# Adaptive convolution and mixture of experts on one core: taps on their rectangle inside the image, and two taps per dilation summed in PSUM

## The diff under test

Images have no zeros around them any more: `XD` and `XP` are 32x32, and the clearing of three tiles at the start goes. Each tap is computed only where its shifted image lies inside: `reach(d, k)` gives these rows and columns. A tap's product lies compact in its buffer, in two pieces if it has more than 512 pixels (`pieces`), else in one: 68 pieces in all instead of 72. Spreads, products, GpSimd's adds, the logits and the accumulations all work on these rectangles; adds and accumulations of a smaller rectangle touch part of each row of the sum. The centre tap, which covers the whole image, comes first wherever a sum begins (`TAP`, `LOGIT_TAP`). In the first three dilations the two taps `D` and `E` become two `P`. GpSimd's fill of an iota table, still behind its adds, now waits for the table's source alone.

```diff
-        RX = sb("RX", [P, 2 * WP * WP])
-        XD = RX[:, 0:WP * WP].rearrange("p (h w) -> p h w", w=WP)
+        RX = sb("RX", [P, TT * (C + E) + P * 4 // 2])
+        XD = RX[:, 0:HW].rearrange("p (h w) -> p h w", w=WW)
...
+        def reach(d, k, r0=0, r1=HH):
+
+            oy, ox = DILS[d] * (k // 3 - 1), DILS[d] * (k % 3 - 1)
+            return max(r0, -oy), min(r1, HH - oy), max(0, -ox), min(WW, WW - ox)
...
+        def pieces(d, k):
+
+            a, b, c, e = reach(d, k)
+            if (b - a) * (e - c) <= HALF:
+                return [(a, b, c, e)]
+            mid = (a + b + 1) // 2
+            return [(a, mid, c, e), (mid, b, c, e)]
...
-        PLAN = ('SsDssEsss', 'SsDssEsss', 'SsDssEsss', 'SPsPsDsPE')
+        PLAN = ('SsPssPsss', 'SsPssPsss', 'SsPssPsss', 'SPsPsDsPE')
+        TAP = 3 * ((4, 3, 0, 5, 7, 2, 1, 6, 8),) + ((4, 3, 5, 7, 2, 1, 6, 8, 0),)
+        LOGIT_TAP = (4, 3, 5, 1, 7, 0, 2, 6, 8)
...
-            for t in (XD, XP[0], XP[1], WCB, W2B):
+            for t in (WCB, W2B):
...
-                        nc.gpsimd.tensor_tensor(SUM2[:, d % 2, :], SUM2[:, d % 2, :], product_buffer(n),
-                                                ALU.add).then_inc(ring_used, 1)
+                        k = TAP[d][n % KK]
+                        total = region(d, k)(SUM2[:, d % 2, :])
+                        nc.gpsimd.tensor_tensor(total, total, compact(product_buffer(n), d, k), ALU.add).then_inc(ring_used, 1)
...
-            pool.wait_ge(logit_done, ND)
+            pool.wait_ge(c16_in, 16)
...
-                    nc.vector.tensor_tensor(plane(buffer[:, h * HALF:(h + 1) * HALF]),
-                                            tap_view(XD, DILS[d], k, h * RH, RH),
-                                            plane(bank(FB_BANK[(2 * n + h) % 3])), ALU.mult).then_inc(prod_done, 1)
+                    nc.vector.tensor_tensor(plane(buffer[:, done:done + size], e - c), seen(XD, d, tap, PIECES[g][1]),
+                                            plane(bank(FB_BANK[g % 3], size), e - c), ALU.mult).then_inc(prod_done, 1)
...
-                    pe.wait_ge(prod_done, 2 * what + h + 1)
-                    source = product_buffer(what)
-                nc.tensor.matmul(bank(6 + h), W2B[:, 1 + d, :], source[:, h * HALF:(h + 1) * HALF], start=False,
+                    pe.wait_ge(prod_done, BEGIN[what + 1])
+                    k, source = TAP[d][what % KK], product_buffer(what)
+                a, b, c, e = reach(d, k, h * RH, (h + 1) * RH)
+                top = reach(d, k)[0]
+                nc.tensor.matmul(plane(bank(6 + h))[:, a - h * RH:b - h * RH, c:e], W2B[:, 1 + d, :],
+                                 compact(source, d, k)[:, a - top:b - top, :], start=False,
```

More of the change, by code:

```diff
@@ L40 @@
 ND = len(DILS)
-PAD = max(DILS)
-WP = HH + 2 * PAD
 HALF = HW // 2
@@ L847, in _ @@
                 kind = PLAN[d][k]
-                if kind in "SD" and d >= 2:
+                if kind in "SD" and d >= 2 and kind in PLAN[d - 2]:
                     dve.wait_ge(acc_done, accumulated(d - 2, kind))
@@ L1206, in logits @@
                     pe.wait_ge(log_done, 2 * d)
+                k = LOGIT_TAP[tap]
                 for h in range(2):
+                    part_ = a, b, c, e = reach(d, k, h * RH, (h + 1) * RH)
                     for i, t in enumerate(XP):
-                        last = nc.tensor.matmul(PS[i * (P // 2):(i + 1) * (P // 2), h, :], WCB[:, tap, d, :],
-                                                tap_view(t, DILS[d], tap, h * RH, RH), start=(tap == 0), stop=(tap == KK - 1))
+                        last = nc.tensor.matmul(plane(PS[i * (P // 2):(i + 1) * (P // 2), h, :])[:, a - h * RH:b - h * RH, c:e],
+                                                WCB[:, k, d, :],
+                                                seen(t, d, k, part_), start=(tap == 0), stop=(tap == KK - 1))
                 if tap == KK - 1:
@@ L1247, in spread @@
                     pe.wait_ge(prod_done, g - 2)
-                nc.tensor.matmul(bank(FB_BANK[g % 3]), k16_("sel")[0:8 * KK, k * P:(k + 1) * P],
-                                 FT[0:8 * KK, d, h * HALF:(h + 1) * HALF], start=True, stop=True).then_inc(fb_done, 1)
+                tap = TAP[d][k]
+                nc.tensor.matmul(bank(FB_BANK[g % 3], (b - a) * (e - c)), k16_("sel")[0:8 * KK, tap * P:(tap + 1) * P],
+                                 plane(FT[0:8 * KK, d, :])[:, a:b, c:e], start=True, stop=True).then_inc(fb_done, 1)
             def accumulate(d, what, h):
@@ L1268, in _ @@
             for h in range(2):
-                for tap in range(KK):
+                for tap, k in enumerate(LOGIT_TAP):
+                    part_ = a, b, c, e = reach(0, k, h * RH, (h + 1) * RH)
                     for i, t in enumerate(XP):
@@ L1272, in _ @@
                             pe.wait_ge(xl_done, 2 * h + i + 1)
-                        last = nc.tensor.matmul(PS[i * (P // 2):(i + 1) * (P // 2), h, :], WCB[:, tap, 0, :],
-                                                tap_view(t, DILS[0], tap, h * RH, RH), start=(tap == 0), stop=(tap == KK - 1))
+                        last = nc.tensor.matmul(plane(PS[i * (P // 2):(i + 1) * (P // 2), h, :])[:, a - h * RH:b - h * RH, c:e],
+                                                WCB[:, k, 0, :], seen(t, 0, k, part_), start=(tap == 0), stop=(tap == KK - 1))
                 last.then_inc(logit_done if h else upper_logit_done, 1)
@@ L1281, in _ @@
             for h in range(2):
-                last = nc.tensor.matmul(bank(6 + h), W2B[:, 0, :], tap_view(XD, 1, KK // 2, h * RH, RH),
+                last = nc.tensor.matmul(bank(6 + h), W2B[:, 0, :], XD[:, h * RH:(h + 1) * RH, :],
                                         start=True, stop=False)
```

80 lines of the change are left out of this document (49 added, 31 removed).

## What the kernel has to compute

```python
def dyn_branch(xd, w_cat, d):
    f = jax.nn.softmax(conv2d(xd, w_cat, dil=d, pad=d), axis=1)
    xp = jnp.pad(xd, ((0, 0), (0, 0), (d, d), (d, d)))
    out = jnp.zeros_like(xd)
    k = 0
    for i in range(3):
        for j in range(3):
            out = out + xp[:, :, i * d:i * d + H, j * d:j * d + W] * f[:, k:k + 1]
            k += 1
    return out
xd = jax.nn.relu(group_norm(conv2d(x, w_scale1), gn1_g, gn1_b))
outs = [dyn_branch(xd, w, d) for w, d in zip((w_cata, w_catb, w_catc, w_catd), (1, 4, 8, 12))]
cat = jnp.concatenate([xd] + outs, axis=1)
y = jax.nn.relu(group_norm(conv2d(cat, w_scale2), gn2_g, gn2_b))
```

## Baseline

| | |
|---|---|
| runs | 347.21, 343.85, 347.11 us; median 347.11 us |
| profiled execution | span 344.3 us from its first to its last instruction; its own time is not given apart |
| TensorE | 290.1 us busy (84%), mean granted clock 0.903 |
| VectorE | 180.4 us (52%) |
| ScalarE | 148.6 us (43%) |
| GpSimd | 201.7 us (59%) |
| before the first tap product | 0 to 38.2 us |
| tap products and their sums, four dilations | 38.2 to 106.7 us |
| all that follows | 106.7 to 344.3 us |

### Profiler output for the unedited kernel

One profiled execution on the slowest core, in us unless ns is written; L12 is line 12 of the kernel. 1 busy time (PEld: TensorE's weight loads), 2 busy tenths in 40 slices (PEclk: granted clock), 3 DMA queues, 4 the chain that ended last, 5 costly groups with the idle time before them and its releaser, 6 DMA issues.

```text
span 344.3 us, 4697 instructions
## 1 busy us (share of the span) xinstructions
PE 290.1 (84%) x1475; PEld 204.3 (59%) x1475; DVE 180.4 (52%) x431; ACT 148.6 (43%) x352; POOL 201.7 (59%) x193
## 2 busy tenths in 40 slices
PE   3999979997999395737999999999999999993054
PEld 0235525352343185616898888888888888882032
DVE  3573597999894778588937111221112222312086
ACT  2562212121102668357756655554554454343082
POOL 9300269787880012077757777777777777775271
PEclk9999998995799989568999999999999999998555
DMA  7100000000000003538434555665666566631585
GB/s 299 63 0 3 0 2 0 0 2 0 0 0 4 0 0 123 185 113 285 154 108 149 182 176 173 201 208 179 177 210 198 177 182 203 198 116 38 207 350 190
DMA packets 13767, 41.79 MB, mean 121 GB/s; under 512 B 3120, under 2 KB 3120, under 8 KB 13744
## 3 DMA queue, kind: packets, MB, share of 16 engines
q1 hardware_dynamic: 8640, 29.52, 25.7%
q0 software_dynamic: 4096, 8.40, 8.1%
q10 hardware_dynamic: 1008, 3.59, 2.6%
HBM read 32.05 MB, written 9.44 MB: 121 GB/s over the span
## 4 chain that ended last, share of the span: by engine, by line
PE 68%; DVE 16%; ACT 6%; DMA 5%; issue 3%; POOL 1%; DVEq 0%; SPq 0%; POOLq 0%; ACTq 0%
PE PS L1398 20%; PE PS L1409 20%; PE PS L1262 6%; PE PS L1248 4%; PE PS L1209 4%; DVE PRF L860 3%; DMA X<-x 3%; PE PS L1326 2%; DVE PRF L1164 2%; PE PS L1365 2%; PE PS L1387 2%; PE PS L1420 2%; ACT SCR L658 2%; DMA SCR<-expert_rows 1%; PE PS L1189 1%
## 5 line engine op out<-in xcount | busy, mean ns | idle before, releaser
L693 ACT ACTIVATE MV<-PS,WE 128x256 f32<-128x256 f32 x156 | 61.1, 474 | 57.3 <-PE PS L1398 57.3
L517 POOL DMA_INDIRECT expert_rows<-RX,dsti x64 | 62.6, 978 | 22.1 <-issue 17.4
L1398 PE MATMUL PS<-SCR,WE 128*128 (+1 forms) x312 | 75.2, 385 | 0.0
L1409 PE MATMUL PS<-MV,WE 128*128 128x256 f32 x312 | 73.8, 379 | 0.0
L472 POOL TENSOR_TENSOR PRF<-PRF 128x1024 f32<-128x1024 f32 x21 | 49.5, 2361 | 41.3 <-DVE PRF L860 39.8
L1409 PEld LDWEIGHTS PS<-MV,WE 128*128 128x128 f32 x312 | 59.0, 190 | 7.7
L1398 PEld LDWEIGHTS PS<-SCR,WE 128*128 128x128 f32 x312 | 57.3, 194 | 6.7 <-issue 0.2
L510 POOL DMA_INDIRECT RX<-token_rows,dsti x46 | 45.1, 981 | 17.3 <-issue 17.3
L1124 DVE TENSOR_SCALAR PRF<-PS,WE 128x256 f32 x30 | 14.5, 484 | 69.3 <-PE PS L1409 68.8
L860 DVE TENSOR_TENSOR PRF<-RX,PS 128x512 f32<-128x512 f32 x66 | 41.8, 677 | 6.8 <-PE PS L1248 6.7
L1248 PE MATMUL PS<-FT,k 72*128 72x512 f16 x72 | 28.7, 427 | 4.0 <-DVE PRF L860 2.5
(11 more groups left out here) (245 smaller groups left out, 386.0 us busy)
## 6 DMA issues: line engine op xcount, KB each, us to landing
WE<-experts SPq DMA_DIRECT2D x39, 514.5 KB, 3.6
token_rows<-SCR SPq DMA_DIRECT2D x4, 512.0 KB, 4.3
SCR<-expert_rows SPq DMA_DIRECT2D x4, 512.0 KB, 8.1
SCR<-expert_rows ACTq DMA_DIRECT2D x4, 512.0 KB, 8.4
out<-PRF SPq DMA_DIRECT2D x8, 256.0 KB, 2.2
X<-x ACTq DMA_DIRECT2D x2, 512.0 KB, 6.2
X<-x SPq DMA_DIRECT2D x2, 512.0 KB, 8.2
first_token_rows<-SCR SPq DMA_DIRECT2D x2, 512.0 KB, 2.6
```

The source lines that it names most:

```text
L517: nc.gpsimd.indirect_dma_start(yr, bass.IndirectOffsetOnAxis(ap=dsti[:, 1, q:q + 1].bitcast(U32), axis=0), YS[:, q % NR, :], None).then_in ...
L693: last = nc.scalar.activation(GF[:, j % 2, c * STEP:(c + 1) * STEP], first_layer(j, c), ACT.Gelu, bias=part(j, "b1")[:, c:c + 1])
L1398: last = nc.tensor.matmul(first_layer(j, c), part(j, "w1")[:, c * P:(c + 1) * P], columns, start=True, stop=True)
L1409: last = nc.tensor.matmul(second_layer(j), part(j, "w2")[:, c * C:(c + 1) * C], GF[:, j % 2, c * STEP:(c + 1) * STEP], start=(c == 0), sto ...
```

## On the chip

New time over old: 0.9725, so faster.

The changed kernel takes 335.39 us (median of four, 334.66 to 335.59) where the kernel before takes 346.31 (median of four, 343.85 to 347.21): the ratio on record is 0.9725, with a 95% interval of 0.9658 to 0.9792 (the plain quotient of the two medians is 0.968). The forecast was 336.5. The profiled execution spans 333.8 us against 344.3 before.

A forecast was written before the change was run, and what follows sets the result against it. VectorE was taken to lead or tie in three dilations, TensorE to bind the fourth. Pieces 55.2 plus hand-overs 3.3 made 58.5 against 68.5 us; with 0.6 earlier start, 10.6 off the median 347.1: 336.5 us, range 331 to 342.

The forecast's parts named there:

- The term of d=4's logits: Before the first product TensorE's logits of dilation 4 have fewer columns, so the products start 0.6 us earlier.
- The pieces: Each dilation cut into A, B, C, the busier of VectorE and TensorE taken in each; together 55.2 us after the change.
- the hand-overs: Stage time that the sum by busier engine doesn't hold: 1.1 us at each of three dilations, 3.3 in all.
- nothing between the pieces: Rival: the 3.3 us of hand-overs vanish as VectorE's long add is gone, 333.2 us; chance 0.12.
- the one on the clock: Rival: TensorE falls to half clock at d=8, its B takes 12.2, 5.2 us more, 341.7 us; chance 0.13.
- the same A: Turns 0 to 6 of a dilation, spreads and turned logits; at d=4 followed by clock 0.99, counted against a fall.
- B piece: Turns 7 to 14 of a dilation: logits of two dilations on, accumulations, softmax; VectorE's softmax there counted at 2.3 us.
- The first two dilations gain nothing; the gain lies at d=8 and d=12.: At d=1 and d=4 TensorE's turns 7 to 14 take what VectorE loses: 15.6 us each; d=8 11.8, d=12 12.2.
- Full price on TensorE: Rival: accumulations writing broken rows of PSUM last as long as a full bank, 346.6 us, no change; chance 0.09.
- broken rows on GpSimd: Rival: GpSimd's adds on broken rows cost extra per row, 4.0 us each, 5.9 slower, 353 us; chance 0.06.
- The rule weighed: VectorE's L840 would meet a busy GpSimd and lose up to 2.0 us per dilation: 338.5 us instead of 336.5.
- Clearing at zero: Three of five GpSimd memsets at the start go; counted as zero, though up to 1.45 us without TensorE's cover.

The follow-up runs named there:

- the copy of the change: The changed kernel run again, nothing altered, on another chip, for a second profile: 339.83 us (335.38 to 340.73).
- the kernel before with fillers: The kernel before plus two matmuls into unread columns in turns 0 to 6 of the first three dilations: 347.16 us, ratio 1.0066.
- with the turned logits first: The changed kernel plus two unread matmuls per turn 0 to 6 (first three dilations), turned logits issued before accumulations in each turn: 331.9 us, ratio 0.9657.
- The two taps alone: The kernel before with only the new plan letters, TensorE accumulating two taps per dilation, full columns and padded image kept: 350.57 us, ratio 1.0176.
- the changed kernel with fillers: The changed kernel plus two matmuls into unread columns in turns 0 to 6 of the first three dilations: 332.45 us, ratio 0.9679.
- the mixed plan with fillers: Changed kernel, but VectorE adds the taps at d=1 and d=4; turned logits before accumulations; two unread matmuls per turn 0 to 6: 336.0 us, ratio 0.9788.

## Afterwards

### Why the prediction was right, and where its working was not

**The sum.** 10.6 us were forecast and the spans differ by 10.5, but its parts are other ones. Forecast: 0.6 at the start, 10.0 in the stage, nothing behind it. In the two profiles: 2.6, 6.3 and 1.6. Of these, 1.4 of the 1.67 at the start and the 1.6 behind are no work of the change: XD came at 20.9 to 22.4 us in the five profiles with the clearing and at 20.2 to 21.3 in the nine without, following TensorE's statistics, and behind the stage a group of 28 token matmuls took 3.48 us here and 5.12 before, but 5.15 in the copy of the change and 3.48 in the kernel before with fillers. So 3.0 us of favourable chance made up for most of the 3.7 missing in the stage. The total was right for a reason that the working did not have. That it was luck the later sets show: in the medians the copy gained 5.4 us (339.83 against 345.19; by its two quicker executions, 335.38 and 339.09, some 8) and the change with its clearing put back 5.4 too (339.46 against 344.86, ratio 0.9821 [0.9725, 0.9918]). Those times lie inside the stated range, but the gain is half to three quarters of the forecast one.

**The start.** Own gain 0.93, forecast 0.6. The term of d=4's logits is right (2.96 to 2.33 us of wait, 0.63); I left out that d=1's logits shrink too, 0.28 ahead of the first softmax step.

**The stage.** The pieces came to 55.2 and the hand-overs to 3.3. With the clock held the stage is 56.4, or 55.4 with the turned logits first, so the pieces hold in sum and the hand-overs were put too high: the rival of nothing between the pieces, in a kernel that is kept at its clock. In part this is errors that cancel: the 56.4 hold 3.4 us of softmax waits that no piece has, and the pieces of 15.6, 15.6, 11.8 and 12.2 stand against 16.1, 15.1, 12.5 and 11.7 with the turned logits first. With the hand-overs, by dilations: 16.5, 16.5, 13 and 12 forecast, 16.5, 15.4, 12.8 and 11.7 measured. As the kernel runs, half clock adds 6 to 8 us (62.2, 63.2, and 64.5 with the clearing put back).

**The step that failed** is the one on the clock. I took it as a rival at d=8 alone, at 5.2 us, and said that the same A at d=4 having been followed by 0.99 spoke against it. It fell at d=1, d=4 and d=8 in one profile and from d=4 on in another (1.00, 0.90, 0.68 and 0.76). The rival's price was about the right size, its place was not. And where TensorE binds, half clock reaches the time: d=1 takes 18.5 us at 0.82 and 16.5 at 1.00, d=4 17.6 at 0.81 and 15.4; before, d=8 took 18.3 at 0.63 and 17.4 at 0.90.

**The missed wait.** "Softmax" stood in VectorE's B piece as 2.3 us with no condition. Its condition is the last turned logits, and the change puts an accumulation ahead of them: 5.1 us idle in the first profile, 3.4 at full clock. The order of the two instructions in turn 7 was there to be read. Removing it saves about 1.0 us of stage at full clock, because VectorE then waits for spreads.

**"The first two dilations gain nothing; the gain lies at d=8 and d=12."** Right as the kernel runs: 18.5 and 17.6 against 17.2 and 16.6, then 14.4 and 11.7 against 18.3 and 16.4. With the clock held in both, or nearly (0.90 at d=8 before), d=1 gains nothing (16.5 against 16.6), d=4 2.1, d=8 4.6 and d=12 4.6 us, so at d=4 the claim falls. The two taps alone, 1.8% slower than before, fit the little that the first two give.

**Full price on TensorE, broken rows on GpSimd.** Both fall. Of the groups by shape in the changed kernel with fillers, where the clock is full:

```profile
L1303 PE MATMUL PS<-PRF,W2B 128*128 128x512 f32 x18 | 9.1, 594 | 0.0
...
L1303 PE MATMUL PS<-MV,W2B 128*128 128x192 f32 x4 | 1.0, 324 | 0.0
```

192 columns written in eight broken rows take 0.32 us on the mean, half of a full bank's 0.59 (each accumulation leaves two such records, which overlap). An accumulation of 15x31 takes 0.88 us from start to start (48.78 to 49.66 in the changed kernel), where about 0.8 was foretold. GpSimd's 784 columns take 1.85 us. (By the prediction's own numbers its chain passes 57 us at 3.5 us per broken add, some 50 ns per row, not at 3.7 and 57; that decides nothing here.) The estimate of some 85 ns per row, from what the Trainium skill ("GPSIMD Engine Reference", Performance pitfalls) states for many small reads, would have made it over 4 us: its gathers are no model for rows of an add.

**The rule weighed.** L840 took 0.47 us in the earlier trace rows; as L869 it takes 1.11, 1.30 and 1.34. GpSimd's adds in the same moments:

```profile
46.18 2.44 POOL L503 TENSOR_TENSOR PRF<-PRF 128x992 f32<-128x992 f32 x1 [0.16 <-DVE PRF L893]
...
61.26 4.36 POOL L503 TENSOR_TENSOR PRF<-PRF 128x896 f32<-128x896 f32 x2 [1.85 <-DVE PRF L893]
...
77.32 3.79 POOL L503 TENSOR_TENSOR PRF<-PRF 128x768 f32<-128x768 f32 x2 [0.84 <-DVE PRF L893]
```

They end at 48.62, 65.62 and 81.11; L869 ends at 48.96, 65.96 and 81.44, 0.33 to 0.34 behind in all three. It waits for GpSimd's add to finish. The Trainium skill ("SBUF — State Buffer", Who interferes with whom) states that a VectorE instruction with two SBUF inputs contends with a GpSimd one that reads SBUF; the three rows agree. The price was 0.8 us, not the bound of 2.0, and in this profile it was no loss: L837, 1.43 us on the mean before, is down to 0.52 as L866. The collision moved from one softmax step to a later one, and it moved because the add ahead of it went: in the mixed plan with fillers L869 takes 0.47 us at d=1 and d=4, where VectorE's add (L900) still stands ahead, and 1.34 at d=8, where it doesn't.

**Clearing at zero.** Right where it was put back. In the first profile of the change its going was worth some 0.25 us: TensorE's statistics, which the prediction took as the cover, come early enough in some executions to leave no cover.

### What to carry to other kernels

When work moves to another engine, go through what stands behind each new instruction in that engine's order, and who waits for it; the busy sums showed how much TensorE takes on, not that a softmax step would stand behind it. Split a change into its halves before believing in either: here one half carried the gain and the other gave some of it back. And a total that agrees proves no working: compare it part by part, and take a second profile of the unchanged kernel to see which parts belong to the execution.

### What the hardware showed unexpectedly

**Half clock doesn't fall at the same places in every execution of one program.** The changed kernel lost the full clock at 38.5, 55.6 and 78 us in one profile (with the clearing put back, d=1 and d=4 read 0.82 and 0.81 as there), from about 54, 72 and 86 us on in another (d=8 at 0.68, d=12 at 0.76); the medians of two sets of executions are 335.39 and 339.83 us. TensorE ran mostly spreads, small turned logits or nothing ahead of these places. Two fillers per turn kept 1.00 throughout in two programs, but not in the two that have TensorE idle in B (busy 1.78 of 4 us, then 0.50). That the idleness is the cause fits these profiles, but not the kernel before with fillers: at the same place its TensorE idles for 1.72 us and keeps its clock.

```profile
48.00:52.00 4.00, 2.25 (x17) 0.97 (x17) 4.00 (x6) 1.33 (x2) 1.27 (x2) 1.00 0.00 0
```

No run doses the idleness, so the cause of the falls stays open.

**The start and the tokens differ by execution as well.** XD is written between 20.2 and 22.4 us, and 28 token matmuls take 3.48 or 5.1 us, in the versions before and after alike.
